# Image-tiled attention: projections, contexts and output product in 32-row tiles, with twelve filler matmuls

## What was changed

In half 0 the weights are copied into `wtile`, one block of 32 columns for each of the eight chunks of features (16 of them zero), and `project_tiles` puts each image's queries, keys and values straight onto its own 32 partitions with 96 matmuls of 65 columns. Half 1 keeps the three matmuls and the four regrouping DMAs; its queries, keys and values are then copied by GpSimd. A unit is now four groups of two images, and each of its eight scores is a matmul over that image's 32 rows. `contexts` works on two units at once: 16 matmuls for the contexts and 16 for the sums, each to 32 rows of the output, with the features on the partitions; the division is a Ln and an Exp on ScalarE and a product on VectorE. The transposes back and the DMAs of the contexts are gone. The output product is 32 matmuls, eight to an image, over 32 rows each. The residual is added on VectorE. Of the fillers, those of the start stay, the others (WARM_START and what follows) go, and twelve stand at new places: two ahead of the transposes of unit 2, two ahead of those of unit 3, four ahead of the scores of unit 4 and four ahead of half 0's output product. The activation tables are loaded fewer times, and token network and norm work is reordered. Cut to its core (from GpSimd's copies on, lines that go are left out with the rest):

```diff
-UG = 2
-UNIT = UG * HI
-UNITS = GROUPS // UG
+PART = GROUPS // 2
+UI = 2
+UNIT = UI * PART
+UNITS = GROUPS * HI // UNIT
...
-WARM_START = (1, 2)
-WARM_REGROUP = 1
-WARM_ROUTE = 2
-WARM_TAIL = 2
-WARM_UNIT = 128
...
+        def image_rows(i):
+            return slice(32 * i, 32 * i + 32)
...
-            for h in range(HALVES):
-                sp.wait_ge(s_qk, 2 * (h + 1))
-                sp.wait_ge(s_v, h + 1)
-                sp.wait_ge(s_zero, h + 1)
-                for i in range(HI):
-                    sp.dma_start(qkv_c[32 * i:32 * i + DH, h].rearrange("d j c t -> d j (c t)"),
-                                 qkv_f[:, h, i].rearrange("p c t -> p (c t)")).then_inc(s_qkvc[h][i], 16)
-            for h in range(HALVES):
-                sp.wait_ge(s_ctxc, 2 * (h + 1))
-                for i in range(HI):
-                    sp.dma_start(ctx_f[:, h, i, :], ctx_c[32 * i:32 * i + DH, h]).then_inc(s_ctxf[h], 16)
+            sp.wait_ge(s_qkv, 2)
+            sp.wait_ge(s_vout, 1)
+            sp.wait_ge(s_zero, 1)
+            for i in range(HI):
+                sp.dma_start(qkv_c[32 * i:32 * i + DH].rearrange("d j c t -> d j (c t)"),
+                             qkv_f[:, i].rearrange("p c t -> p (c t)")).then_inc(s_qkvc[i], 16)
...
+            nc.gpsimd.tensor_copy(wtile[:, :, :, 0:DH],
+                                  wqkvo_s[:].rearrange("p c (d j) -> p c j d", j=CHUNKS)).then_inc(s_wtile, 1)
...
+            regrouped(pool)
+            nc.gpsimd.tensor_copy(*chunk_rows(q_l, 0)).then_inc(s_lq1, 1)
+            nc.gpsimd.tensor_copy(*chunk_rows(k_l, 1)).then_inc(s_lk1, 1)
+            nc.gpsimd.tensor_copy(*chunk_rows(v_l, 2)).then_inc(s_lv, 1)
...
+            def denominators(m):
+                act.wait_ge(s_pv, m + 1)
+                nc.scalar.activation(lden[:], denominator(m), ACT.Ln).then_inc(s_lden, 1)
+                act.wait_ge(s_lden, m + 1)
+                if m >= 1:
+                    act.wait_ge(s_ctxn, m)
+                nc.scalar.activation(rden[:], lden[:], ACT.Exp, scale=-1.0).then_inc(s_rden, 1)
+
+            value_tiles(0)
+            output_weights(1)
+            qk_out(0)
+            unit_exp(0)
+            value_tiles(1)
             qk_out(1)
...
+            unit_exp(1)
+            unit_copy(0)
+            unit_exp(2)
+            unit_copy(1)
+            unit_copy(2)
+            unit_exp(3)
+            denominators(0)
+            unit_copy(3)
+            denominators(1)
+
+            unit_exp(4)
+            attended_square(0)
+            unit_copy(4)
+            unit_exp(5)
+            norm_rstd(1, 0, ln_var_bank(1, 0))
+            values(0)
+            values(1)
+            unit_exp(6)
             hidden_square(0)
+            unit_copy(5)
             norm_rstd(2, 0, ln_var_bank(2, 0), 1.0 + EPS)
...
+            unit_copy(6)
+            unit_exp(7)
+            denominators(2)
+            unit_copy(7)
...
+            def tile_rows(c, tokens):
+                t, done = ((q_l, s_lq), (k_l, s_lk))[c]
+                n = tokens.stop - tokens.start
+                dve.wait_ge(s_tile_mm[c], 1)
+                nc.vector.tensor_tensor(
+                    t[:, 0, tokens].rearrange("p t (b j) -> p b j t", b=2), tiles(c, 0, 2)[:, :, :, tokens],
+                    cols_s[:, C_TILE + CHUNKS * c:C_TILE + CHUNKS * (c + 1)].rearrange("p (b j) -> p b j", b=2)
+                    .unsqueeze(3).to_broadcast([EMB, 2, HI, n]), ALU.add).then_inc(done, 1)
...
+            def context_norm(m):
+                h, part = m // 2, m % 2
+                t_mid, j_mid = PART * TOKENS // CHUNKS, PART * TOKENS % CHUNKS
+                if part == 0:
+                    edge, edge_j, whole, tokens = slice(t_mid * CHUNKS, HT), slice(0, j_mid), slice(0, t_mid * CHUNKS), slice(0, t_mid)
+                else:
+                    edge, edge_j, whole, tokens = (slice(0, CHUNKS - j_mid), slice(j_mid, CHUNKS), slice(CHUNKS - j_mid, HT),
+                                                   slice(t_mid + 1, TOKENS))
+                dve.wait_ge(s_rden, m + 1)
+                nc.vector.tensor_tensor(ctx_c[:, h, edge_j, t_mid], context(m)[:, edge], rden[:, edge], ALU.mult)
+                nc.vector.tensor_tensor(ctx_c[:, h, :, tokens].rearrange("p j t -> p t j"),
+                                        context(m)[:, whole].rearrange("p (t j) -> p t j", j=CHUNKS),
+                                        rden[:, whole].rearrange("p (t j) -> p t j", j=CHUNKS),
+                                        ALU.mult).then_inc(s_ctxn, 1)
+
+            def attended_sum(h):
+                dve.wait_ge(s_cen[1], h + 1)
+                dve.wait_ge(s_cwo, 3)
+                nc.vector.scalar_tensor_tensor(out=attended_rows_of(xc[:, 1, h], h), in0=attended(h), scalar=cbo[:],
+                                               in1=attended_rows_of(n1[:, h], h), op0=ALU.add, op1=ALU.add).then_inc(s_xc[1], 1)
 
             def attended_rows(h):
                 dve.wait_ge(s_rstd[1], h + 1)
...
+                nc.vector.tensor_tensor(z[:, h], xc[:, 1, h], rstd[:, 1, h], ALU.mult).then_inc(s_z, 1)
...
             softmax_shift(0)
             softmax_shift(1)
...
+            value_out()
+            softmax_shift(2)
+            values(0)
+            values(1)
+            softmax_shift(3)
+            context_norm(0)
+            context_norm(1)
+
+            softmax_shift(4)
+            attended_sum(0)
+            softmax_shift(5)
+            softmax_shift(6)
+            attended_rows(0)
+            hidden_rows(0)
+            softmax_shift(7)
             flat_rows(0)
             router_logits(0)
             router_group(0)
             router_shift(0)
             router_compare(0)
+            context_norm(2)
             router_rank(0)
             router_top(0)
             router_norm(0)
@@ -861,17 +891,18 @@
             route_columns(0)
             route_parts(0)
             route_rest(0)
+            context_norm(3)
             gated_hidden(0)
             gated_hidden(1)
             expert_hidden(0, 0)
             expert_hidden(0, 1)
             gated_hidden(2)
             expert_hidden(0, 3)
...
+            attended_sum(1)
+            gated_hidden(3)
+            expert_hidden(0, 4)
             attended_rows(1)
             hidden_rows(1)
...
+            def project(c):
+                pe.wait_ge(s_n1, 2)
+                if c == 2:
+                    pe.wait_ge(s_lv, 1)
+                mm(bank(qkv_bank(c), HT), wqkvo_s[:, c], n1[:, 1], start=True, stop=True).then_inc(s_qkv_mm, 1)
+
+            def project_tiles(c, half):
+                pe.wait_ge(s_n1, 1)
+                pe.wait_ge(s_wtile, 2)
+                if c == 2:
+                    pe.wait_ge(s_XB, 2)
+                    pe.wait_ge(s_cwo, 2 + half)
+                for j in range(HI):
+                    for i in range(HI):
+                        last = mm(tiles(c, half)[image_rows(i), 0, j], wtile[:, c, half * HI + j],
+                                  n1[:, 0, i * TOKENS:(i + 1) * TOKENS], start=True, stop=True)
+                if c == 2 or half == 1:
+                    last.then_inc(s_tile_mm[c], 1)
 
             centered_weights()
             center_positions(0)
             token_net(0, 0)
             token_net(0, 1)
+            token_net(1, 0)
             embed(0)
             tokens_out(0)
+            token_net(1, 1)
             token_var(0)
...
             center_positions(1)
...
             embed(1)
             tokens_out(1)
+
+            def output_tiles(half):
+                pe.wait_ge(s_wtile, 2)
+                if half == 1:
+                    pe.wait_ge(s_n1, 1)
+                for j in range(HI):
+                    for i in range(HI):
+                        last = mm(PS[image_rows(i), (1, 6)[half], j * EMB:(j + 1) * EMB], wtile[:, 3, half * HI + j], center,
+                                  start=True, stop=True)
+                if half == 0:
+                    pe.wait_ge(s_XB, 1)
+                    last = mm(PS[:, 4, 0:1], center, cols_s[:, C_BO:C_BO + 1], start=True, stop=True)
+                last.then_inc(s_cwo_mm, 1)
+
+            output_tiles(0)
+            project_tiles(0, 0)
+            project_tiles(0, 1)
+            pe.wait_ge(s_cwo, 2)
+            project_tiles(1, 0)
+            project_tiles(1, 1)
             token_var(1)
...
+            project_tiles(2, 0)
...
             def unit_scores(n):
...
+                h, part, i0 = unit_place(n)
                 if n >= 2:
...
+                    pe.wait_ge(s_sub, n if n == ALL_UNITS - 1 else n - 1)
                 if n == 0:
...
+                    pe.wait_ge(s_lq, 2)
+                    pe.wait_ge(s_lk, 1)
+                if n == 1:
                     pe.wait_ge(s_lk, 2)
...
                 if n == UNITS:
                     pe.wait_ge(s_lq1, 1)
...
+                    pe.wait_ge(s_lk1, 1)
                 q_h = q_l[:, h].rearrange("p t j -> p (t j)")
...
```

(193 more changed lines are left out.)

310 lines of the change are left out of this document (68 added, 242 removed).

## The computation

```python
# tokens: per image, a noisy linear layer pair with a Mish gate, then W3 and the positions; cls token in front
h = concat([cls_tok, tok(x)], axis=1)                  # 8 images x 65 tokens x 128
h = h + attn(layernorm(h))
h = h + ffn(layernorm(h))

def attn(x):
    Q, K, V = x @ Wq.T + bq, x @ Wk.T + bk, x @ Wv.T + bv
    Q, K, V = (t.reshape(B * 8, 65, 16) for t in (Q, K, V))   # a plain reshape of each image
    p = softmax(einsum('bqd,bkd->bqk', Q, K) * 16 ** -0.5, axis=-1)
    context = einsum('bqk,bkd->bqd', p, V).reshape(B, 65, 128)
    return layernorm(context @ Wo.T + bo + x) * gamma + beta

def ffn(x):
    x = layernorm(x) * ln_scale + ln_bias
    out = swiglu(x @ shared_in_w.T) @ shared_out_w.T + shared_out_b
    comb, cnt = route(x)      # the better of 2 groups, softmax over its 4 experts, the best 2
    hid = swiglu(x @ expert_in_w.T)
    out = out + cnt @ expert_out_bias
    for e in range(8):
        out = out + comb[:, e:e + 1] * (hid @ expert_out_weight[e].T)
    return out
```

## The kernel as it stood

| | before |
|---|---|
| median of three timings | 91.64 us (91.60 to 91.68) |
| time of the profiled execution | 90.78 us |
| its span in the profile | 89.0 us |
| TensorE busy | 78.4 us (88%) |
| VectorE busy | 52.1 us (59%) |
| ScalarE busy | 44.2 us (50%) |
| GpSimd busy | 17.5 us (20%) |
| granted TensorE clock | 1.00 in every stretch |

### Its profile

One profiled execution on the slowest core, in us unless ns is written; L12 is line 12 of the kernel. 1 busy time (PEld: TensorE's weight loads), 2 busy tenths in 40 slices (PEclk: granted clock), 3 DMA queues, 4 the chain that ended last, 5 costly groups with the idle time before them and its releaser, 6 DMA issues.

```text
span 89.0 us, 1461 instructions
## 1 busy us (share of the span) xinstructions
PE 78.4 (88%) x516; PEld 60.9 (68%) x516; DVE 52.1 (59%) x144; ACT 44.2 (50%) x89; POOL 17.5 (20%) x22
## 2 busy tenths in 40 slices
PE   4999698979979799979899979699999999699970
PEld 3778367548748489856886958377676888378850
DVE  4947662338786728537814248972365888694710
ACT  0854769768647673574346464739644272400000
POOL 7811492002349910000000000000523000000000
PEclk9999999999999999999999999999999999999999
DMA  1999900160270000001100002000000000010001
GB/s 21 327 388 419 401 7 0 44 135 1 61 118 7 0 0 4 7 4 30 30 0 0 7 0 45 15 0 0 0 0 0 7 0 0 0 60 0 0 0 60
DMA packets 4330, 4.89 MB, mean 55 GB/s; under 512 B 1634, under 2 KB 3426, under 8 KB 4196
## 3 DMA queue, kind: packets, MB, share of 16 engines
q1 hardware_dynamic: 3892, 4.19, 15.4%
q10 hardware_dynamic: 432, 0.62, 2.3%
HBM read 3.48 MB, written 0.27 MB: 42 GB/s over the span
## 4 chain that ended last, share of the span: by engine, by line
PE 53%; DVE 17%; ACT 10%; DMA 8%; SPq 4%; issue 4%; ACTq 0%; DVEq 0%
PE PS L1153 14%; DMA qkv_c<-qkv_f 8%; PE PS L909 5%; PE PS L1026 5%; SPq L348 4%; PE PS L1107 4%; PE PS L1005 3%; ACT lnv L461 3%; ACT rstd L464 2%; DVE mx L691 2%; DVE prob L696 2%; PE PS L954 2%; PE PS L1141 2%; PE PS L927 2%; PE PS L963 2%
## 5 line engine op out<-in xcount | busy, mean ns | idle before, releaser
L1153 PE MATMUL PS<-hsc,weo_s 128*128 128x260 f32 x56 | 14.0, 382 | 0.0
L832 DVE TENSOR_TENSOR hsc<-hid,PS 128x520 f32<-128x520 f32 x14 | 9.4, 692 | 4.5 <-PE PS L1141 4.5
L1153 PEld LDWEIGHTS PS<-hsc,weo_s 128*128 128x128 f32 x56 | 9.9, 190 | 2.0
L909 PE MATMUL PS<-zeros 128*128 128x256 f32 (+1 forms) x30 | 9.8, 457 | 1.2 <-DVE zeros L601 1.2
L1026 PEld LDWEIGHTS PS<-v,probT 65*65 65x65 f32 x128 | 8.5, 139 | 3.0 <-ACT probT L522 2.6
L1026 PE MATMUL PS<-v,probT 65*65 65x17 f32 x128 | 8.7, 210 | 1.0 <-ACT probT L522 1.0
L691 DVE TENSOR_REDUCE mx<-PS 65x8 f32<-65x520 f32 x8 | 5.6, 696 | 6.4 <-PE PS L1005 6.4
L402 POOL TENSOR_TENSOR hsp<-hid,cb_s 128x520 f32<-128x520 f32 x2 | 2.6, 1284 | 33.5 <-ACT cb_s L565 33.5
L1005 PE MATMUL PS<-k_l,q_l 128*65 128x260 f32 x32 | 8.4, 383 | 0.0
L909 PEld LDWEIGHTS PS<-zeros 128*128 128x128 f32 x30 | 6.8, 237 | 2.3 <-DVE zeros L601 1.2
L1107 PE MATMUL PS<-flat,win_s 128*128 128x260 f32 x32 | 7.9, 385 | 0.0
(11 more groups left out here) (147 smaller groups left out, 136.8 us busy)
## 6 DMA issues: line engine op xcount, KB each, us to landing
weo_s<-weo SPq DMA_DIRECT2D x1, 1024.0 KB, 7.3
qkv_c<-qkv_f SPq DMA_DIRECT2D x8, 97.5 KB, 3.5
wtok_s<-wtok SPq DMA_DIRECT2D x2, 256.0 KB, 3.7
win_s<-win SPq DMA_DIRECT2D x1, 512.0 KB, 5.4
ctx_f<-ctx_c SPq DMA_DIRECT2D x8, 32.5 KB, 2.1
out<-o_s SPq DMA_DIRECT2D x2, 130.0 KB, 1.8
x_s<-patches ACTq DMA_DIRECT2D x1, 256.0 KB, 3.1
x_s<-patches SPq DMA_DIRECT2D x1, 256.0 KB, 4.7
```

The lines of the kernel that those rows point to most:

```text
L832: nc.vector.tensor_tensor(hsc[:, n % 3], hid[:, h, NK:PAIRS], bank(cb_bank(e), HT).unsqueeze(1).to_broadcast([EMB, NK, HT]), ALU.mult).the ...
L909: mm(bank(b, n), zeros[:, 0:EMB], zeros[:, 0:n], start=True, stop=True)
L1153: last = mm(bank(y_bank(h), HT), weo_s[:, e, k], src[:, k], start=False, stop=(e == EXPERTS - 1 and k == NK - 1))
```

## Forecast, written ahead of the run

A chain through each unit was taken to bound the kernel where the change acts, with TensorE without slack and VectorE the next floor. Sum: 91.6 - 5.0 (router earlier) + 0.5 (expert stage), forecast 87.0 us, range 83.5 to 92.0.

## Measured

Run time went up by 6.3%.

The changed kernel takes 97.8 us (median of 96.81, 97.61, 97.92 and 99.04) where the kernel before takes 91.7 us (a fourth execution of it, besides the three timings, took 96.2). The ratio is 1.063, with an interval of 1.053 to 1.074: slower by 6 us. It is taken from the executions within 1.5% of the fastest of each kernel, which leaves out 99.04 and 96.2.

What follows compares the result with a forecast made beforehand.

Steps and rivals of the forecast that it cites:

- The forecast's main condition: Added small matmuls on TensorE: those on different 32-row or 32-column parts overlap; no run had shown it.
- the forecast's rival: 192 added small matmuls run serially: 22 us against some 3, half hidden, ending near 96 us; slower overall 0.15.
- Half 0 earlier: Half 0 up to its router: first scores about 20.5 instead of 22.5, router 47.5 instead of 52.5, saving 5 us.
- 5 us of fillers: Filler matmuls on TensorE: 5 us added in place of nearly as many.
- the pace it set out from: Attention units before the change: the chain repeats every 3.27 us on average.
- about 2.3: Attention units after the change: expected at about 2.3 us, VectorE setting a floor of 2 us a unit.
- The step that failed: Expert stage, 27.61 us of TensorE in 31.70: stays, with about 0.5 us returned there.
- the moved pair and the longer product: In the expert stage: a moved pair and the longer output product together return about 0.5 us.
- The clock: TensorE's granted clock falling in the thinner stretches: would cost about 2 us, less than the serial matmuls.

## Looking back

### Why the prediction was wrong

The forecast was 87.0 us, 4.6 faster, with 83.5 to 92.0 as its range; 97.8 was measured. Point by point:

- **Do the small matmuls overlap? Yes, but for one place.** The forecast's main condition, that matmuls on different 32-row or 32-column parts run at the same time, held in the main. In the changed kernel 128 projection instructions on four column parts took 1.95 us, 15 ns each; 16 score instructions on two row parts took 0.62 us; 64 output-product instructions on four row parts took 1.99 us. So the forecast's rival, all small matmuls one behind another at 59 ns an instruction, did not come. In one place it did: half 1's output product, in two calls over two row parts each, took 62 ns an instruction.
- **Half 0 earlier: right in direction.** First scores were expected near 20.5 us (20.4 measured), the router of half 0 at 47.5 instead of 52.5 (49.2 measured, or 50.5 in the execution at 0.93). The forecast set 5 us of fillers off against nearly as many that go. It did not see that eight of the new ones stand in line with the output product: 3.8 us on the chain, while the contexts were ready 3 us before the product began. With these eight left out the product came 3.0 us closer behind what stood ahead of the fillers, but the clock fell more, and the median was 99.9 us; that the one brought the other about is not shown. The four other new fillers, 2.1 us on the same chain, were left out in no run. The forecast also misread the pace it set out from: the 3.27 us between units are half 1's. Half 0's units stood 2.05 us apart before, so "about 2.3" was no gain there; 2.5 was measured. What half 0 gained came from its first scores, 2.1 us earlier, and from its output product, which no longer waits behind half 1's first units (39.0 us instead of 44.8).
- **The step that failed: the expert stage "stays", with 0.5 us returned for the moved pair and the longer product.** This is the main cause of the measured outcome: 5.0 us lost there instead of 0.5. From the first broadcasts to half 1's gate logits TensorE is busy nearly throughout, and that stretch grew from 10.6 to 15.7 us, TensorE's busy time in it from 10.5 to 14.4 us. The largest part is half 1's output product: 3.9 us in two calls of two images each, where the kernel before needed 0.9 us for product and residual together. The forecast had not priced it apart; 0.5 us for it and a moved pair has no room even for its time with four parts overlapping. With the four images in one call, each in a bank of its own, it took 2.05 us, and the kernel took 92.9 us in the one execution where the clock held, against 94.9 and 95.4 with two calls (0.8 to 1.7 us less at lower equal clocks). Moving the product to the head of the stage as well gave no more than 1.2 to 1.5 us under the changed kernel at equal clock, since the expert products that it passed then came behind it. The rest of the growth is 1.2 us more of TensorE's idle time, most of it a wait for half 1's second norm ahead of the gate logits, and 0.9 us in which it counts as busy. That is no further work: but for the product, the matmuls between these events are the same in both traces, save one instruction at the edge. They stand less close around the waits, as four instructions of one expert product that took 1.10 us instead of 0.88.
- **The router stretch: not in the sum.** From half 0's gate logits to the first broadcasts it took 5.5 us before and 7.0 us in an execution of the changed kernel, with fillers, whose clock held there. The chain shows what stands in the way: the last contexts, their logarithm and exponential on ScalarE, a table load of 1.28 us that the kernel before did while the router was still at work, and two gated products, which the broadcasts wait for. That ScalarE's order is at fault is read from the chain and was not tried alone.
- **The clock: named, but taken too lightly.** The forecast gave it 2 us as a side risk. It fell in 8 of 10 executions of the changed kernel. At a clock of 1.00 the two kernels differ by 4.0 us (95.1 against 91.1); the other 2 us of the measured 6.1 are put down to the clock.

So at full clock, in spans: 3.3 us gained up to the router, 1.4 lost in it, 5.0 lost in the stage behind it, which is 3.1 us slower; the clock took 1.8 us more in the profiled execution at a mean clock of 0.98, from which these stretches are. The two executions at a clock of 1.00 put the difference at 4.0 us and not 3.1; no execution of the changed kernel at 1.00 was profiled, and those of the kernel before spread by 1.4 us (90.73 to 92.12), so the 0.9 us between stays unplaced. What makes the clock fall in one execution and not in the next stays open. It still fell in 3 of 4 executions with four fillers in the gaps of the router, and in 5 of 6 with three in those of half 0.

### What to carry to other kernels

Price row-tiled matmuls by a measured pace, and count how many parts take turns in one call: the same 64 instructions took 62 ns each over two parts and two banks, and 31 ns over four parts and four banks. Before giving TensorE more instructions in one stage, look where the same code also runs: half 0's product took 1.1 us more than before (2.0 against 0.9 with its residual) in a half that came out 3.3 us ahead, while half 1's took 3.0 us more in a stage that had nothing to set against it. A filler on the chain costs what the wait behind it would not have taken anyway, here 3.0 of 3.8 us; to judge one, compare executions at equal mean clock. And before comparing a pace, make sure that both are taken from the same part of the work.
